# Local attention: denominators of four heads on 32 rows each, one reciprocal for two pairs, spread by a selecting matmul

## What was changed

`weigh` now makes numerators only. Those of two pairs stand side by side in bank 2, and ScalarE copies the bank into the arena. A new function `add_up` makes the denominators of four heads at once in bank 3, on 32 rows for each head. VectorE takes one 128x256 reciprocal for the four heads. A new function `spread_recips` multiplies it with a constant matrix `spread4`, which picks the first of a head's 32 rows and spreads it over 64 rows, into both halves of bank 3. VectorE multiplies that with the copied numerators in one product of 128x512. The tables of turns are rewritten for the new stages (not shown), and three semaphores of the setup are merged into one that counts to 3 (not shown).

```diff
@@ -176,6 +176,10 @@
     caus = np.where(q[None, :128] <= q[:128, None], 0.0, far)
     put("caus", halves(np.concatenate([caus, caus.T], 1)))
     put("ident", np.eye(P, dtype=f32))
+    spread4 = np.zeros((4, 32, 2, 2, 64), f32)
+    for h in range(4):
+        spread4[h, 0, h // 2, h % 2] = 1.0
+    put("spread4", spread4.reshape(P, 2, P))
     put("identb", np.eye(P).astype(bf16))
     sel3 = np.zeros((P, 8, P), f32)
     for h in range(8):
@@ -1106,15 +1110,29 @@
 
             def weigh(s, pair):
 
-                pr = loc_probs(s, pair)
-                v = loc_buf(s)[2]
-                o = bank(s, 2 + pair % 2).rearrange("p (two q) -> p two q", two=2)
-                for part in range(2):
-                    for kt, q0, z, at in ((0, 0, LOOK, 0), (1, P, SEQ, LOOK)):
-                        for hh in range(2):
-                            va = kt * VL + (2 * pair + hh) * 64
-                            last = pe.matmul(o[64 * hh:64 * hh + 64, part, q0:z], v[:, va:va + 64] if part == 0 else ones_sq[:, 0:64],
-                                             pr[:, hh, at:at + z - q0], start=part == 0 and kt == 0, stop=part == 1 and kt == 1, skip_group_check=True)
+                pr, v = loc_probs(s, pair), loc_buf(s)[2]
+                for kt, q0, z, at in ((0, 0, LOOK, 0), (1, P, SEQ, LOOK)):
+                    for hh in range(2):
+                        va = kt * VL + (2 * pair + hh) * 64
+                        last = pe.matmul(bank(s, 2, z - q0, pair % 2 * SEQ + q0)[64 * hh:64 * hh + 64], v[:, va:va + 64],
+                                         pr[:, hh, at:at + z - q0], start=kt == 0, stop=kt == 1, skip_group_check=True)
+                if pair % 2 == 1:
+                    last.then_inc(*sig("weighed_ready", s).up())
+
+            def add_up(s, pair):
+
+                for kt, q0, z, at in ((0, 0, LOOK, 0), (1, P, SEQ, LOOK)):
+                    for h in range(4):
+                        last = pe.matmul(bank(s, 3, z - q0, q0)[32 * h:32 * h + 32], ones_sq[:, 0:32],
+                                         loc_probs(s, pair + h // 2)[:, h % 2, at:at + z - q0],
+                                         start=kt == 0, stop=kt == 1, skip_group_check=True)
+                last.then_inc(*sig("o_ready", s).up())
+
+            def spread_recips(s):
+
+                pe.wait_ge(*sig("recips_ready", s).next(pe))
+                for n in range(2):
+                    last = pe.matmul(bank(s, 3, SEQ, n * SEQ), w["spread4"][:, n], loc_buf(s)[8][:, 0:SEQ], start=True, stop=True)
                 last.then_inc(*sig("o_ready", s).up())
 
             for s in (yield start + 36):
@@ -1123,17 +1141,25 @@
             for pair in range(1, 4):
                 for s in (yield start + 36 + 3 * pair):
                     pe.wait_ge(*sig("exp_done", s).next(pe))
+                    if pair == 2:
+                        add_up(s, 0)
                     scores(s, pair)
                     shift_scores(s, pair)
                     if pair == 3:
-                        pe.wait_ge(*sig("heads_copied", s).next(pe))
+                        pe.wait_ge(*sig("values_out", s).next(pe))
                     weigh(s, pair - 1)
+                if pair == 2:
+                    for s in (yield start + 43):
+                        spread_recips(s)
             for s in (yield start + 48):
                 pe.wait_ge(*sig("exp_done", s).next(pe))
                 pe.wait_ge(*sig("heads_copied", s).next(pe))
+                add_up(s, 2)
                 weigh(s, 3)
-            for s in (yield start + 54):
-                pe.wait_ge(*sig("heads_copied", s).next(pe))
+            for s in (yield start + 50):
+                spread_recips(s)
+            for s in (yield start + 53):
+                pe.wait_ge(*sig("values_out", s).next(pe))
             yield from out_tensor(pe, start + 54, lambda s, c, t: loc_buf(s)[0][:, c * SEQ + t * P:c * SEQ + (t + 1) * P],
                        [w[f"L0f_wo{l}"][:, c, :] for c in range(4)], b=0, waits="heads_copied")
 
@@ -1195,6 +1221,11 @@
                     act.wait_ge(*sig("st_ready", s).next(act))
                     act.activation(loc_probs(s, pair), psum[s][:, 0:2 * BANK].rearrange("p (h q) -> p h q", h=2)[:, :, 0:LOOK + P], ACT.Exp)\
                        .then_inc(*sig("exp_done", s).up())
+                if pair >= 2:
+                    for s in (yield start + (42.5 if pair == 2 else 48.5)):
+                        act.wait_ge(*sig("weighed_ready", s).next(act))
+                        act.activation(loc_buf(s)[8][:, BANK:2 * BANK], bank(s, 2), ACT.Identity)\
+                           .then_inc(*sig("values_out", s).up())
             yield from shift_scalar(act, start + 57.5)
             yield from feat_scalar(act, start + 65, scale=cols[:, 0:1], bias=cols[:, 1:2])
             for s in (yield start + 70.5):
@@ -1264,14 +1295,15 @@
                 dve_done(dve, dve.tensor_tensor(rest, src, d[0][:, :, 0], ALU.subtract))
                 dve_done(dve, dve.tensor_copy(d[1], twice(rest)))
                 dve.tensor_tensor(d[2], twice(rest), d[1], ALU.subtract).then_inc(*sig("max_split", s).up())
-            for pair in range(4):
-                for s in (yield start + 41 + 3 * pair):
-                    out = loc_buf(s)[0][:, pair * SEQ:(pair + 1) * SEQ]
+            for half in range(2):
+                for s in (yield start + 41 + 7 * half):
                     dve.wait_ge(*sig("o_ready", s).next(dve))
-                    o = bank(s, 2 + pair % 2).rearrange("p (two q) -> p two q", two=2)
-                    r = loc_buf(s)[8][:, (pair % 2) * SEQ:(pair % 2 + 1) * SEQ]
-                    dve_done(dve, dve.reciprocal(r, o[:, 1]))
-                    dve.tensor_tensor(out, o[:, 0], r, ALU.mult).then_inc(*sig("heads_copied", s).up())
+                    dve.reciprocal(loc_buf(s)[8][:, 0:SEQ], bank(s, 3, SEQ)).then_inc(*sig("recips_ready", s).up())
+                for s in (yield start + 44 + 7 * half):
+                    dve.wait_ge(*sig("o_ready", s).next(dve))
+                    dve.wait_ge(*sig("values_out", s).next(dve))
+                    dve.tensor_tensor(loc_buf(s)[0][:, half * BANK:(half + 1) * BANK], loc_buf(s)[8][:, BANK:2 * BANK], bank(s, 3),
+                                      ALU.mult).then_inc(*sig("heads_copied", s).up())
             for s in (yield start + 56):
                 dve.wait_ge(*sig("out_ready", s).next(dve))
                 dve.tensor_tensor(inner[s][:].rearrange("p t d -> p (t d)"), inner[s][:].rearrange("p t d -> p (t d)"),
```

More of the change, by code:

```diff
@@ L80 @@
     "gpsimd": (1,
-        "0100110100001110100101110100000100011111111010000000011111111001100010000100011111111010000000011111"
+        "0100111000001111010010110100000100011111111010000000011111111001100100001000011111111010000000011111"
         "11100011101001101001100101001110010101100101100101"),
     "scalar": (2,
-        "1001110100100101000100000101110111110100100101111001000011000010111001111101001001011110010110001011"
-        "1100000000010111011110100101010111010100001100000101110111101010010101110101000101000000000111100001"
@@ L86 @@
[L86 to L89, removed]
-    "tensor": (2,
[L91 to L98, removed]
@@ L99 @@
-    "vector": (4,
[L100 to L106, removed]
+        "1001110101000101000100000101110111110100100001110111010100001100001011100111110100100001110111010101"
@@ new lines @@
+        "1001010111000000001011100111110100100001110111010100001100001011100111110100100001110111010100010100"
+        "0000000111000011100111111100001111001001100011011101101110010000000010000100101111101000111101000000"
+        "0011111000011100101010111111100001011100010111101101101101101000101000110011001100110111101000111010"
+        "0000000111100001111111110000001111000110010011111011111001011010000010000000111000011011111110000011"
+        "110011010000110111011011110110100111000110010110100101"),
@@ new lines @@
+    "tensor": (2,
+        "0011110000101010001001000101110100101010101001011010101010101010110101110101000110001010111001001010"
+        "1010100101101010101010101011010111011011011100100001000010111001001010101010010110101010101010101101"
+        "0111010100011000101011100100101010101001011010101010101010110101110110011001000001100000011011001110"
+        "1010110110101100101001011010101010100100010000000000000000001000010000010001001010110111111111101101"
+        "1111111110111011110101101100110010000110001010110101110101011100010110110101010100011010010011000000"
+        "1001001010010010100100110110010011011001001101101110111111110110111111110101000001100010001011001011"
+        "1010101110011001010111101011110011010100110010010000000001101100111010101101101011001010010110101111"
+        "11010100101010111001010100101011100100110101"),
@@ new lines @@
+    "vector": (4,
+        "0000110001111011011011010000100101111011010010010011001100000110110011110010010110110110100101011010"
```

(20 more changed lines are left out.)

## The program it belongs to

```python
def local_attention(q, k, v):
    b, h, n, d = q.shape
    w = n // WINDOW
    bq = q.reshape(b, h, w, WINDOW, d) * QK_SCALE
    ...
    sim = jnp.einsum('bhwid,bhwjd->bhwij', bq, bk)
    i = bt[:, :, None]
    j = btk[:, None, :]
    mask = (i < j) | (i > j + WINDOW) | (j == -1)
    sim = jnp.where(mask, -jnp.finfo(sim.dtype).max, sim)
    attn = jax.nn.softmax(sim, axis=-1)
    out = jnp.einsum('bhwij,bhwjd->bhwid', attn, bv)
    return out.reshape(b, h, n, d)

def _layer(x, wqkv, qs, ksc, wo, lg, lb, w1, b1, w2, b2):
    h = shift_token(x)
    qkv = h @ wqkv
    ...
    q = l2norm(q) * qs
    k = l2norm(k) * ksc
    q, k = rotary_xpos(q, k)
    o = local_attention(q, k, v)
    ...
    x = x + o @ wo
    h = shift_token(x)
    ...
    h = a * jax.nn.gelu(g, approximate=False)
    x = x + h @ w2 + b2
    return x

# the sublayer, which the network calls at positions 1 and 3 of its 16:
for l in range(DEPTH):
    x = _layer(x, wqkv[l], ...)
```

## Baseline

| | |
|---|---|
| time, median of 3 | 7791.5 us (7791.04 to 7796.41) |
| the profiled execution | 7794.22 us, span 7792.4 us |
| PE busy | 5440.1 us (70%), 41986 instructions |
| DVE busy | 4763.1 us (61%), 9808 instructions |
| ACT busy | 2695.2 us (35%), 4476 instructions |
| POOL busy | 1701.3 us (22%), 1996 instructions |
| mean granted TensorE clock | 0.843 of full speed |
| 200 to 260 us, two samples in local attention | PE busy 51.71 us, DVE 43.19 us, ACT 17.59 us of 60 us |
| chain that ended last | PE 53%, DVE 30%, ACT 9%, POOL 4%, issue 3% |

### One profiled run, no edit

The page is one execution under the profiler, slowest core; times in us unless marked ns, Lnnn a source line. Parts: engine busy times, 40 slices in busy tenths (PEclk is TensorE's granted clock), DMA queues, the critical chain, the costliest instruction groups (busy, mean ns, idle before and its releaser), DMA issues.

```text
span 7792.4 us, 103887 instructions
## 1 busy us (share of the span) xinstructions
PE 5440.1 (70%) x41986; PEld 3695.7 (47%) x41986; DVE 4763.1 (61%) x9808; ACT 2695.2 (35%) x4476; POOL 1701.3 (22%) x1996
## 2 busy tenths in 40 slices
PE   1788637886478864788647886478864788647886
PEld 0456424564245642456424564245542455424554
DVE  6773577735776457764577645775457754577544
ACT  0334323343233432334323343133431344313443
POOL 3220142201422014210142101421014210142101
PEclk9899768997689986899868998689976899868997
DMA  2000000000000000000000000000000000000000
GB/s 82 1 1 1 2 2 1 1 1 2 2 1 1 1 2 2 1 1 1 1 3 1 1 1 1 3 1 1 1 1 2 1 1 1 3 1 1 1 1 2
DMA packets 20098, 26.56 MB, mean 3 GB/s; under 512 B 4256, under 2 KB 16416, under 8 KB 19360
## 3 DMA queue, kind: packets, MB, share of 16 engines
q1 hardware_dynamic: 19616, 19.90, 0.8%
HBM read 17.80 MB, written 2.10 MB: 3 GB/s over the span
## 4 chain that ended last, share of the span: by engine, by line
PE 53%; DVE 30%; ACT 9%; POOL 4%; issue 3%; SPq 0%; DVEq 0%; DMA 0%; POOLq 0%; ACTq 0%
PE psum L441 6%; PE psum L1492 6%; PE psum L1510 6%; PE psum L1116 4%; PE psum L1037 3%; ACT arena L726 3%; PE psum L831 3%; DVE maxima L935 3%; PE psum L423 3%; PE psum L1080 2%; PE psum L1147 2%; POOL rstd L378 2%; PE psum L855 2%; DVE arena L1273 2%; PE psum L772 2%
## 5 line engine op out<-in xcount | busy, mean ns | idle before, releaser
L377 POOL TENSOR_SCALAR rstd<-mv 128x2 f32<-128x2 f32 (+2 forms) x448 | 101.6, 227 | 5092.5 <-DVE mv L364 3228.3
L423 PE MATMUL psum<-ident,tok 128*128 128x128 f32 x416 | 104.9, 341 | 826.8 <-DVE tok L533 521.8
L935 DVE TENSOR_REDUCE maxima<-psum 128x4 f32<-128x1024 f32 (+1 forms) x512 | 572.4, 1151 | 113.1 <-PE psum L806 109.3
L726 ACT ACTIVATE arena<-psum 128x1024 f32<-128x1024 f32 (+1 forms) x512 | 495.2, 971 | 380.7 <-PE psum L863 379.1
L1273 DVE RECIPROCAL arena<-psum 128x256 f32<-128x256 f32 x256 | 449.5, 1756 | 223.1 <-PE psum L1116 219.6
L1492 PE MATMUL psum<-arena,L1f_w 128*128 128x256 f32 x2048 | 531.4, 383 | 0.0
L1037 PE MATMUL psum<-L0f_wqkv,arena 128*128 128x512 f32 x768 | 472.4, 736 | 70.5 <-DVE arena L1246 53.8
L1510 PE MATMUL psum<-arena,L1f_w 128*128 128x256 f32 x2048 | 521.3, 379 | 0.0
L1531 ACT ACTIVATE arena<-psum 128x512 f32<-128x512 f32 x512 | 305.4, 596 | 571.1 <-PE psum L1510 571.0
L423 PEld LDWEIGHTS psum<-ident,tok 128*128 128x128 f32 x416 | 51.6, 162 | 899.9 <-DVE tok L533 531.0
L378 POOL TENSOR_TENSOR rstd<-rstd,minus_half 128x2 f32<-128x2 f32 (+3 forms) x464 | 448.4, 966 | 38.7
(11 more groups left out here) (380 smaller groups left out, 12686.3 us busy)
## 6 DMA issues: line engine op xcount, KB each, us to landing
L1f_w<-in_L1f_w SPq DMA_DIRECT2D x2, 2048.0 KB, 10.8
tok<-in_x SPq DMA_DIRECT2D x16, 128.0 KB, 2.2
out<-resid SPq DMA_DIRECT2D x16, 128.0 KB, 1.8
L0f_wqkv<-in_L0f_wqkv SPq DMA_DIRECT2D x2, 768.0 KB, 5.8
L3b_dec<-in_L3b_dec SPq DMA_DIRECT2D x1, 768.0 KB, 7.7
L0f_w<-in_L0f_w SPq DMA_DIRECT2D x2, 341.0 KB, 6.2
L0a_w<-in_L0a_w SPq DMA_DIRECT2D x2, 256.0 KB, 3.2
L0f_wo<-in_L0f_wo SPq DMA_DIRECT2D x2, 256.0 KB, 6.2
```

The source lines that it names most:

```text
L423: last = pe.transpose(psum[s][:, b * BANK + i * P:b * BANK + (i + 1) * P], src(s, i), w["ident"][:])
L726: act.activation(p, src, ACT.Exp, scale=a.scale).then_inc(*sig("exp_done", s).up())
L935: dve.tensor_reduce(maxima[s][:, at:at + 4].rearrange("p (i h) -> p h i", h=2), psum[s][:, first * BANK:(first + 2) * BANK].rearrange("p ( ...
```

## Expected

The prediction took local attention's path to alternate between TensorE and VectorE. Its terms, -78 us for reciprocals, -40 us for the queue and about 50 us back for TensorE, gave about -68 us: 7725 us, range 7650 to 7815.

## Measured

New time over old: 1.0141, so slower.

The changed kernel takes 7903.2 us (median of 4, 7897.5 to 7906.1), the kernel before 7791.3 us in the same comparison: a ratio of 1.0141, 95% interval 1.0124 to 1.0159, about 112 us slower. The forecast was 7725 us, faster. Ratios are to the kernel before of the same comparison, with a 95% interval.

What follows compares the result with a forecast made beforehand.

Steps and rivals of the forecast that it cites:

- 118 us gained on VectorE: Local attention: 78 us off the path from fewer reciprocals plus 40 us from a shorter VectorE queue.
- 50 us lost on TensorE: Local attention: TensorE's extra work, nearly all on the path, gives back about 50 us.
- VectorE's saving, 245 us busy: Local attention, 128 half passes: one reciprocal and product replace two of each, 1.9 us less VectorE work each, 245 us.
- half of the reciprocals' 156 us goes, -78 us: Local attention: reciprocals hold 2% of the span on the chain, about 156 us; half of that goes, -78 us.
- -40 us for a shorter queue: Local attention: a shorter VectorE queue lets the other sample's steps start sooner, put at -40 us.
- the new stall: Local attention: the round trip matmul, reciprocal, spread, product stalls TensorE's in-order queue some 0.5 us a half pass.
- the case against itself: TensorE already bounds local attention: 52 us count fully, the round trip stalls it, near 7850 us; slower had chance 0.18.
- TensorE's extra work, 52 us: Each half pass: denominators 0.72 us and spreading 0.93 us replace 1.24 us of ones weighing, 0.4 us more, 52 us in all.
- Its price: TensorE's extra work in local attention is nearly all on the path, costing about 50 us of its 52 us.

## Review

### Why the prediction was wrong

The main cause: TensorE bounds local attention, and the change gives it two f32 matmuls that spread the reciprocals, in each of 128 half passes (a half pass is two pairs of heads of one sample in one layer). They take 1.00 us a half pass in the changed kernel and 1.06 us with the tables of turns of before. (A table of turns is the fixed order in which the stages of the two samples are merged on an engine.) With those tables, the new code took 7916 us against 7798 us for the kernel before. With the same tables and only the spreading in bf16 (0.35 us), it took 7794 us, level with the kernel before (ratio 0.999, 0.998 to 1.000). TensorE's busy time fell by 132 us and its idle time did not fall: 90 us are the spreading matmuls, and the rest is other work that no longer ran at the lower level of TensorE's granted clock (1355 us busy at 1.2 GHz in place of 1451 us).

With the new tables, as the change has them, this edit gives back only 34 of the 112 us. The spreading gets as much cheaper, but TensorE then works at 1.2 GHz for 58 us more (1345 to 1403 us) and idles for 27 us more.

The forecast of 7725 us was a sum: 118 us gained on VectorE, 50 us lost on TensorE. Point by point:

- **VectorE's saving, 245 us busy: right, within 19 us.** It is 226 us less busy.
- **"On the path, half of the reciprocals' 156 us goes, -78 us", and -40 us for a shorter queue: this step failed.** The chain of waits had 2% of the span on the reciprocals, and the sum took half of that, and more, as gain. With half of the reciprocals left out of the kernel before, and nothing else changed, 225 us of VectorE's time bought 65 us. The main part was one wait, TensorE's ahead of the output projection (72.7 to 9.9 us); TensorE's idle time fell by 48.5 us in all, and it was 16 us less busy, with 35 us less of its work at 1.2 GHz. The other reciprocals that the chain names had TensorE's work right beside them. The 118 us were nearly twice what the saving was worth.
- **Even the 65 us were not kept: the sum put the new stall at nothing.** A half pass now goes matmul, reciprocal, spreading matmul, product. Against that kernel with half of the reciprocals, the new code with cheap (bf16) spreading on the tables of before has 71 us more idle time on TensorE (span less busy: 2303.8 to 2374.5 us): the wait ahead of the output projection is back at 55.8 us, and 23.5 us ahead of the spreading are new. The prediction named this stall, at 0.5 us a half pass or 64 us, and put it only in the case against itself.
- **TensorE's extra work, 52 us: too small.** On the chain a half pass got 3.12 us in place of 2.48 us, 82 us in all; over the whole trace it is 80 us. Spreading took 1.00 us on average, up to 1.06 us, and not 0.93 us, and the numerators alone 0.69 us a pair, where half of a pair's 1.24 us, 0.62 us, had been set down for them. Only the denominators came out well, 0.68 us against 0.72 us: sixteen instructions on 32 columns in little more than half the 1.24 us reckoned for sixteen on 64. The page "TensorEngine Tiling (Array Packing)" of the Trainium skill ("Theoretical Speedup") gives up to 4x at 32 columns and up to 2x at 64. The trace comes near that step of two, with 1.8 to 1, if the 1.24 us, an estimate, is right.
- **Its price: right in kind, since it counts in full.** One more matmul of 0.47 to 0.58 us in each half pass, 70 us in all, with nothing waiting for it, made the kernel before 73 us slower. "Perfetto Trace Analysis" of the Trainium skill ("Identifying Performance Opportunities") says to improve the most-contended engine. In the stretch from 200 to 260 us of the kernel before that was TensorE, busy for 51.7 of 60 us, against 43.2 us on VectorE; the change unloads VectorE.

On the tables of before, the spans split the loss into steps: -65 us for fewer reciprocals (7792.4 to 7727.9 us), +62 us for the rest of the new code with cheap spreading (to 7789.9 us), +123 us for f32 in place of bf16 (to 7913.2 us). They are successive differences, so their sum, 121 us, is no proof of the parts. The +62 us are 71 us more idle time and 9 us less busy time.

The rewritten tables are the second part. On the new code they are worth 13 us (7916 to 7903 us), which is not clear of noise, on the old code they cost 206 us (8003 us), and with bf16 spreading 75 us (7794 to 7869 us). With them cheap spreading gives back only 34 us, as the second local sublayer stays at 159 us. What holds it there is mostly the clock: TensorE's busy time at 2.4 GHz falls by 8.7 us in this sublayer, and its busy time at 1.2 GHz grows by 6.3 us and its idle time by 1.9 us. Why this order of work brings the lower level more often stays open. TensorE's waits of 9.15 us in each round ahead of one matmul of the third sublayer are not it: with that matmul moved behind other work they went, and the kernel got 55 us slower. A way to keep the single reciprocal without spreading on TensorE was not tried.

### What to carry to other kernels

Ask of each engine what a microsecond of it is worth in the stage: here 1.0 on TensorE and 0.3 on VectorE, by one kernel with a little work added and one with some left out. Both prices have in them what the granted clock did: the same edit gave back 122 us on one table of turns and 34 us on the other, so split TensorE's busy time by the level of the clock before explaining a difference. A share of the chain of waits says where the last path ran, not what a shorter step gives back. And in this kernel the worth of a fixed order of two interleaved streams changed with the code: compare codes on one order first, then orders, and don't take the largest idle row for the cost.

### What the runs showed of the hardware

- What an f32 matmul on the whole array costs depends on what TensorE did right before it. One of 224 columns took 0.58 us in the 96 places where it stood right behind a bf16 matmul on 64 rows, and 0.47 us in the 32 places where it stood right behind a matmul on the whole array, 0.10 us less. The two spreading matmuls of the changed kernel show the same: 1.06 us right behind matmuls on 64 rows, 0.96 us right behind two on the whole array.
- The granted clock moved a matmul's time by a factor of nearly 1.8: an instruction of the input projections (128x512, f32) took 622 ns on average at 2.4 GHz and 1094 to 1104 ns at 1.2 GHz.
- The reciprocal takes 1.76 us for 128x256 whether it writes f32 (1755 ns) or bf16. Groups by form, bf16 spreading on the tables of before:

```profile
L1302 DVE RECIPROCAL arena<-psum 128x256 bf16<-128x256 f32 x128 | 224.6, 1755 | 265.0 <-PE psum L1126 264.5
```
